# Four-layer residual stack (two RNNs, a mixture of experts, a modulated linear layer): two tables of step numbers, one for the weight splits on VectorE and one for the warming matmuls on TensorE, are rewritten

## The chip, the core and the metric

One core of a Trainium2 chip runs the whole program. The metric is the device time of one execution in microseconds (us). Three executions of the kernel before took 93.45, 93.23 and 105.02 us; the median is 93.45 us.

Engines are called as the profile calls them: PE is TensorE's matmuls, PEld its weight loads, DVE is VectorE, ACT is ScalarE, POOL is GpSimd, SP is SyncE, which issues most DMAs here.

## The reference, cut to what matters

`x` has 32 sequences of 32 time steps with 128 features. Four residual layers follow each other:

```python
# layers 1 and 2: a plain recurrent network, h_t = tanh(x_t @ Wx + b + h_{t-1} @ Wh), h_0 = cond
x = x + rnn(x, cond, Wx0, Wh0, b0)
x = x + rnn(x, cond, Wx1, Wh1, b1)
# layer 3: a shared expert and four routed experts, 128 -> 512 -> 128
out = 0
for e in range(4):
    out = out + w_be[:, e] * mask[e] * (gelu(x @ ew1[e] + eb1[e]) @ ew2[e] + eb2[e])
x = x + out + gelu(x @ sw1 + sb1) @ sw2 + sb2
# layer 4: a linear layer scaled by cond, its outputs normalised ("demod")
x = x + (x * ys) @ weight * d
```

`w_be` are gate weights (top 2 of 4) that come from means of `x` over time, and `mask` switches expert 1 off in the middle third of the time steps and expert 2 off in the first third.

## The kernel before, in words

Everything is kept feature-major (128 features on the partitions, time and sequence along the free axis), so each layer's matmul takes the layer before as it stands.

**Steps.** Each engine's program is written out by hand as one loop `for s in range(ALL_STEPS)`. Step s holds one step of the first RNN (s below 32: a matmul, L724, then a tanh on ACT, L320) and, six steps behind (`LAG = 6`), one of the second (L736, L324). Tables of step numbers say in which step each engine does its other work. Engines meet through semaphores only; on each engine the instructions stand in a fixed row and a waiting one holds up all behind it.

**RNN inputs.** Four time steps make a group. After group g of layer 1, in step 4g+3, DVE adds `x1T = xT + h1` (L446). TensorE multiplies that by the second input matrix (L713, `input_two`) ahead of layer 2's group g: in steps 5, 9 and 12 for g = 0, 1, 2 (`WX1_STEP`), in step 4g+6 from g = 3 on. DVE then forms `x2T = x1T + h2` (L455) for each finished group of layer 2, in steps 9, 13, ..., 37. Three sums over time for the gate follow it (L461).

**Experts.** The third layer is cut into 12 units (an expert and a range of time steps), each into four blocks of 128 hidden units. Block k has its "up" matmuls in step 11+2k (L757 or L759 to L761), gelu on ACT (L334), and its "down" matmuls in step 18+2k (L782 or L786 to L788). Units 0 and 1 and the last run in plain fp32. All others run as three fp32r products, for which weights, inputs and hidden values are split into a rounded part and a rest: `w_hi` (a cast) and `w_lo = w - w_hi` (a subtraction).

**The splits of the weights.** Each of the five experts (SHARED is number 4) has an up matrix and a down matrix of 128x512 values, and each matrix needs one cast and one subtraction on DVE: `split_up` (L391 to L396) and `split_down` (L398 to L403). They wait for the matrix's DMA and are called in the steps that `SPLIT_STEP` names, a pair (step of up, step of down) for each expert; `weight_rank`, the place in `SPLIT_ORDER`, is the count that TensorE waits for (`up_ready`, `dn_ready`).

```python
def split_up(e):
    dve.wait_ge(up_in[e], 16)
    nc.vector.tensor_copy(up_hi[:, e, :], up_raw[:, e, :]).then_inc(up_top, 1)
    dve.wait_ge(up_top, weight_rank[e] + 1)
    nc.vector.tensor_tensor(up_lo[:, e, :], up_raw[:, e, :], up_hi[:, e, :].bitcast(f32),
                            ALU.subtract).then_inc(up_ready, 1)
```

The inputs are split in two halves of 512 columns: `x_hi` (L467) and `x_lo` (L472). The second half needs the last x2T, of step 37; its rest is written in step 39, and block 16, the first of unit 4, in step 43, waits for it (`x2_ready` of 2).

**DMA.** SP issues the weights in `WEIGHT_ORDER` = SHARED, 0, 3, 1, 2, up before down. DVE's smaller jobs of the first 20 steps (`bias_col` L614, `s_eps` L428, the gate's inputs L409 to L412, the demod's first guess L433 and L434 and its three Newton rounds L438 to L440) stand in fixed steps too.

**Warming matmuls.** `keep_warm(n)` (L663 to L666) issues n bf16 matmuls of 128x512 on a constant into a PSUM bank that nobody reads. `WARM_STEP[s]` is how many in step s, behind the RNN's matmuls of the step.

Of the kernel before, what the change touches and what calls it, by code (L numbers as in the profile page):

```python
# [13 lines left out]
SHARED = E  # L14
# [28 lines left out]
WEIGHT_ORDER = [SHARED, 0, 3, 1, 2]  # L43

X_CHUNKS = [(0, 1, 0, None), (1, 2, 1, 1), (2, 4, 2, 3), (4, 8, 0, 4)]
SPLIT_ORDER = [SHARED, 3, 1, 0, 2]
SPLIT_STEP = {SHARED: (11, 13), 3: (17, 20), 1: (25, 27), 0: (29, 31), 2: (32, 34)}
WX0_STEP = {1: 2, 2: 6, 3: 10, 4: 14}
WX1_STEP = {0: 5, 1: 9, 2: 12}

# [2 lines left out]


WARM_START, WARM_WAIT = 7, 2
WARM_STEP = [2, 2, 1, 1, 0, 1, 0, 0, 1, 0, 1, 0, 1, 0, 1, 0]
LIST_STEP, DEMOD_STEP = 8, 7
PSUM_FROM = 15
PLAIN_UNITS = 2
# [8 lines left out]
def build(nc, x, cond, wx0, wh0, b0, wx1, wh1, b1, gate_w, gate_b, time_w, time_b,  # L68
# [4 lines left out]
    with ctx:  # L73
# [113 lines left out]
        def end_step(u):  # L187
            return FILL0 + 2 * (u * NB + NB - 1 + AHEAD) + 1

        early_units = [u for u in routed_units if end_step(u) < GATE_END]  # L190
        late_units = [u for u in routed_units if end_step(u) >= GATE_END]
        weight_rank = {e: i for i, e in enumerate(SPLIT_ORDER)}

# [174 lines left out]
        def _(dve):  # L368
# [22 lines left out]
# [7 lines that stand above are left out]
            def split_down(e):  # L398
                dve.wait_ge(dn_in[e], 16)
                nc.vector.tensor_copy(dn_hi[:, e, :, :], dn_raw[:, e, :, :]).then_inc(dn_top, 1)  # L400
                dve.wait_ge(dn_top, weight_rank[e] + 1)
                nc.vector.tensor_tensor(dn_lo[:, e, :, :], dn_raw[:, e, :, :], dn_hi[:, e, :, :].bitcast(f32),
                                        ALU.subtract).then_inc(dn_ready, 1)  # L403
# [65 lines left out]
            def x2_rest(h):  # L469
                cols = slice(h * N // 2, (h + 1) * N // 2)  # L470
                dve.wait_ge(x2_top, h + 1)
                nc.vector.tensor_tensor(x2_lo[:, cols], x2T[:, cols], x2_hi[:, cols].bitcast(f32),  # L472
                                        ALU.subtract).then_inc(x2_ready, 1)
# [129 lines left out]
            for s in range(ALL_STEPS):  # L603
# [24 lines left out]
                for h in range(2):  # L628
                    if s == X2_SPLIT[h]:
                        x2_round(h)  # L630
                    if s == X2_SPLIT[h] + 1:
                        x2_rest(h)
                for e in SPLIT_ORDER:
                    if SPLIT_STEP[e][0] == s:
                        split_up(e)
                    if SPLIT_STEP[e][1] == s:
                        split_down(e)
# [24 lines left out]
        def _(pe):  # L662
            def keep_warm(n, into=y_ps[0]):  # L663
                for _ in range(n):
                    nc.tensor.matmul(into[:].rearrange("p (r c) -> p r c", c=P), warm_src[:],  # L665
                                     warm_src[:].rearrange("p (r c) -> p r c", r=1).broadcast_to([P, 512 // P, P]), start=True, stop=True)  # L666
# [36 lines left out]
            def input_two(g):  # L703

                t = g * G
                if g == 0:
                    pe.wait_ge(wx1_in, 16)
                if g == 1:
                    pe.wait_ge(xT_ready, 3)
                if g >= 2:  # L710
                    pe.wait_ge(tanh2_done, t if g >= 3 else t - G)
                pe.wait_ge(x1_ready, g + 1)
                nc.tensor.matmul(rnn_view(1, t), wx1_sb[:], x1T[:, t * B:(t + G) * B], start=True, stop=False, skip_group_check=True)  # L713
# [111 lines left out]
            for s in range(ALL_STEPS):  # L825
# [10 lines left out]
                for g, at in WX1_STEP.items():  # L836
                    if s == at:
                        input_two(g)
                if s < len(WARM_STEP):
                    keep_warm(WARM_STEP[s])  # L840
                if s == LIST_STEP:
# [55 lines left out]
```

## Time and profile before

| what | value |
|---|---|
| three executions | 93.45, 93.23, 105.02 us |
| median | 93.45 us |
| the profiled execution | 93.77 us |
| its span, first to last instruction | 91.9 us |
| mean granted TensorE clock | 0.995 |
| PE busy | 84.8 us (92%), 494 instructions |
| DVE busy | 62.1 us (68%), 164 instructions |
| ACT busy | 59.0 us (64%), 146 instructions |
| POOL busy | 17.0 us (19%), 30 instructions |

The profiled execution is 0.32 us above the median. Of its 93.77 us, 1.9 us lie outside the span. PE's busy share says that it has hardly any pauses, not that it works at its peak, since matmuls are pipelined and their ends are modelled. Rows of a timeline overlap for the same reason: how fast an engine moves on is read from start to start of neighbouring rows, not from durations.

### The profile page before, as it was taken

What the parts mean: (1) busy time and instruction counts of PE and PEld (TensorE: products, weight loads), DVE (VectorE), ACT (ScalarE), POOL (GpSimd) and SP (SyncE); (2) the same over time, 40 slices, a digit from 0 to 9 for tenths busy, and PEclk for the clock granted to TensorE, in tenths of its full rate; (3) what the DMA queues carried; (4) which work ended last, traced back from release to release, by engine and by line L of the source; (5) the groups of instructions that cost most, each with busy time, mean ns of one, the idle gap of its engine ahead of it and who ended that gap; (6) DMA issues with size and microseconds to landing.
All of it is one profiled execution on the core that took longest, in us unless ns stands there. A gap on an engine that the chain in (4) does not pass through costs nothing.

```text
span 91.9 us, 1557 instructions
## 1 busy us (share of the span) xinstructions
PE 84.8 (92%) x494; PEld 70.5 (77%) x494; DVE 62.1 (68%) x164; ACT 59.0 (64%) x146; POOL 17.0 (19%) x30
## 2 busy tenths in 40 slices
PE   5999999999999999999799999999999999999800
PEld 1366889789999996878488898888888889999600
DVE  0022624999967999999985889674663848659820
ACT  0513466677776776555579989798988999923000
POOL 5870000000000000000000000199250233770000
PEclk9999999999999999999999999999999999999997
DMA  0585899300000000000000000000000000000221
GB/s 10 161 207 145 273 302 345 96 0 0 0 7 0 0 7 0 0 0 0 0 0 0 0 0 7 0 0 0 0 0 0 4 0 0 0 11 13 78 85 52
DMA packets 6246, 4.14 MB, mean 45 GB/s; under 512 B 515, under 2 KB 5566, under 8 KB 6238
## 3 DMA queue, kind: packets, MB, share of 16 engines
q1 hardware_dynamic: 5862, 3.82, 14.2%
q0 software_dynamic: 192, 0.14, 0.6%
q10 hardware_dynamic: 184, 0.08, 0.3%
q8 instruction: 4, 0.07, 0.3%
q14 instruction: 4, 0.03, 0.1%
HBM read 3.52 MB, written 0.52 MB: 44 GB/s over the span
## 4 chain that ended last, share of the span: by engine, by line
PE 89%; ACT 3%; DVE 1%; issue 1%; DVEq 0%
PE hid_ps L759 9%; PE y_ps L786 8%; PE hid_ps L761 8%; PE hid_ps L760 8%; PE y_ps L788 8%; PE y_ps L787 8%; PE y_ps L665 7%; PE rnn_ps L736 6%; PE rnn_ps L724 5%; PE hid_ps L757 5%; PE y_ps L782 4%; PE hid_ps L724 2%; PE rnn_ps L713 2%; ACT hid L334 2%; PE rnn_ps L701 2%; PE rnn_ps L799 1%
## 5 line engine op out<-in xcount | busy, mean ns | idle before, releaser
L487 DVE TENSOR_TENSOR hid_lo<-hid_ps,hid_hi 128x512 fp32r<-128x512 f32 (+3 forms) x29 | 17.5, 606 | 10.0 <-ACT hid_hi L339 9.5
L334 ACT ACTIVATE hid_ps<-hid_ps,bias_col 128x512 f32<-128x512 f32 (+3 forms) x29 | 17.3, 595 | 4.1 <-PE hid_ps L761 2.8
L339 ACT ACTIVATE hid_hi<-hid_ps 128x512 fp32r<-128x512 f32 (+3 forms) x29 | 15.4, 532 | 0.9
L759 PE MATMUL hid_ps<-x_hi,up_hi 128*128 128x512 f32 (+3 forms) x36 | 13.6, 378 | 0.7 <-issue 0.7
L786 PE MATMUL y_ps<-hid_hi,dn_hi 128*128 128x512 f32 (+3 forms) x36 | 13.6, 377 | 0.0
L334 ACT ACTIVATE hid<-hid_ps,bias_col 128x128 f32<-128x128 f32 (+4 forms) x19 | 9.4, 496 | 5.9 <-PE hid_ps L757 2.9
L761 PE MATMUL hid_ps<-x_hi,up_lo 128*128 128x512 f32 (+3 forms) x36 | 13.0, 360 | 0.0
L760 PE MATMUL hid_ps<-x_lo,up_hi 128*128 128x512 f32 (+3 forms) x36 | 13.0, 360 | 0.0
L787 PE MATMUL y_ps<-hid_hi,dn_lo 128*128 128x512 f32 (+3 forms) x36 | 12.9, 358 | 0.0
L788 PE MATMUL y_ps<-hid_lo,dn_hi 128*128 128x512 f32 (+3 forms) x36 | 12.9, 358 | 0.0
L320 ACT ACTIVATE h<-rnn_ps,cond_col 128x32 f32<-128x32 f32 x24 | 6.8, 285 | 7.7 <-PE rnn_ps L724 7.7
L736 PE MATMUL rnn_ps<-h,wh_sb 128*128 128x32 f32 x56 | 10.4, 268 | 0.4 <-ACT h L324 0.4
L285 POOL TENSOR_TENSOR w_ys<-w_bc,ysT 128x32 f32<-128x32 f32 x1 | 0.3, 257 | 53.1 <-DVE w_bc L656 53.1
L736 PEld LDWEIGHTS rnn_ps<-h,wh_sb 128*128 128x128 f32 x56 | 8.5, 190 | 1.5 <-ACT h L324 1.2
L724 PEld LDWEIGHTS rnn_ps<-h,wh_sb 128*128 128x128 f32 x48 | 7.6, 189 | 2.1 <-ACT h L320 1.3
L665 PE MATMUL y_ps<-warm_src 128*128 128x512 bf16 x20 | 8.1, 491 | 1.1 <-DVE warm_src L369 1.1
L324 ACT ACTIVATE h<-rnn_ps,cond_col 128x32 f32<-128x32 f32 x28 | 8.0, 286 | 1.3 <-PE rnn_ps L736 1.2
L724 PE MATMUL rnn_ps<-h,wh_sb 128*128 128x32 f32 x48 | 8.6, 261 | 0.2 <-ACT h L320 0.2
L759 PEld LDWEIGHTS hid_ps<-x_hi,up_hi 128*128 128x128 f32 x36 | 6.8, 188 | 2.0 <-issue 1.1
L280 POOL TENSOR_TENSOR mix<-mix,wy 128x512 f32<-128x512 f32 (+2 forms) x5 | 5.8, 1151 | 10.5 <-DVE wy L519 7.3
L761 PEld LDWEIGHTS hid_ps<-x_hi,up_lo 128*128 128x128 f32 x36 | 6.8, 188 | 0.9
L788 PEld LDWEIGHTS y_ps<-hid_lo,dn_hi 128*128 128x128 f32 x36 | 6.8, 188 | 0.9
(142 smaller groups left out, 145.8 us busy)
## 6 DMA issues: line engine op xcount, KB each, us to landing
up_raw<-in_L_cond_ew SPq DMA_DIRECT2D x4, 256.0 KB, 5.9
dn_raw<-in_L_cond_ew SPq DMA_DIRECT2D x4, 256.0 KB, 5.8
out<-o_sb SPq DMA_DIRECT2D x7, 64.0 KB
x_tok<-in_x SPq DMA_DIRECT2D x4, 96.0 KB, 2.9
up_raw<-in_L_cond_sw SPq DMA_DIRECT2D x1, 256.0 KB, 2.7
dn_raw<-in_L_cond_sw SPq DMA_DIRECT2D x1, 256.0 KB, 3.1
x_tok<-in_x SPq DMA_DIRECT2D x2, 64.0 KB
wh_sb<-in_L_cond_Wh SPq DMA_DIRECT2D x2, 64.0 KB, 2.9
```

Of the source, the lines that this page charges most:

```text
L334: nc.scalar.activation(gelu_out(k, n), hid_ps[k % HPS][:, 0:n], ACT.Gelu_apprx_tanh, bias=bias_col[:, e * NB + j:e * NB + j + 1]).then_inc ...
L339: nc.scalar.activation(hid_hi[:, k % HB, 0:n], gelu_out(k, n), ACT.Identity).then_inc(hid_top_act, 1)
L487: nc.vector.tensor_tensor(hid_lo[:, k % HB, 0:n], gelu_out(k, n), hid_hi[:, k % HB, 0:n].bitcast(f32), ALU.subtract).then_inc(hid_ready, 1)
L665: nc.tensor.matmul(into[:].rearrange("p (r c) -> p r c", c=P), warm_src[:], warm_src[:].rearrange("p (r c) -> p r c", r=1).broadcast_to([P ...
L724: nc.tensor.matmul(rnn_view(0, t)[:, t % G, :], wh0_sb[:], h1[:, t, :], start=False, stop=True, skip_group_check=True).then_inc(pre1_ready, 1)
L736: nc.tensor.matmul(rnn_view(1, t)[:, t % G, :], wh1_sb[:], h2[:, t, :], start=False, stop=True, skip_group_check=True).then_inc(pre2_ready, 1)
L759: nc.tensor.matmul(o, up_hi[:, e, w], x2_hi[:, c0:c0 + n], start=True, stop=False)
L760: nc.tensor.matmul(o, up_hi[:, e, w], x2_lo[:, c0:c0 + n], start=False, stop=False)
L761: nc.tensor.matmul(o, up_lo[:, e, w], x2_hi[:, c0:c0 + n], start=False, stop=True).then_inc(hid_mm, 1)
L786: nc.tensor.matmul(o, dn_hi[:, e, j, :], h_hi, start=j == 0, stop=False)
L787: nc.tensor.matmul(o, dn_lo[:, e, j, :], h_hi, start=False, stop=False)
L788: last = nc.tensor.matmul(o, dn_hi[:, e, j, :], h_lo, start=False, stop=j == NB - 1)
```

## The change

It gives the splits other steps and another order, which is now the one in which the weights are issued by SP, and sets two entries of `WARM_STEP` from 0 to 1, those of steps 7 and 13. The entry of step 12 is 1 in both tables.

```diff
-SPLIT_ORDER = [SHARED, 3, 1, 0, 2]
-SPLIT_STEP = {SHARED: (11, 13), 3: (17, 20), 1: (25, 27), 0: (29, 31), 2: (32, 34)}
+SPLIT_ORDER = [SHARED, 0, 3, 1, 2]
+SPLIT_STEP = {SHARED: (8, 10), 0: (12, 13), 3: (15, 17), 1: (19, 21), 2: (25, 27)}
...
-WARM_STEP = [2, 2, 1, 1, 0, 1, 0, 0, 1, 0, 1, 0, 1, 0, 1, 0]
+WARM_STEP = [2, 2, 1, 1, 0, 1, 0, 1, 1, 0, 1, 0, 1, 1, 1, 0]
```

The order on ACT, POOL and SP is the same as before. On DVE, steps 8 to 11 now read as follows (the number behind `up_in` and `dn_in` is the expert, 4 being SHARED):

```order
 L614 COPY bias_col<-hid_ps 128x25 [waits list_ps]
 L428 TENSOR_SCALAR s_eps<-y_ps 128x128 [waits demod_ps]
+L393 CAST up_hi<-up_raw 128x512 [waits up_in4]
+L395 TENSOR_TENSOR up_lo<-up_raw,up_hi 128x512 [waits up_top]
 L455 TENSOR_TENSOR x2T<-x1T,h 128x128 [waits x1_ready,tanh2_done]
+L400 CAST dn_hi<-dn_raw 128x512 [waits dn_in4]
+L402 TENSOR_TENSOR dn_lo<-dn_raw,dn_hi 128x512 [waits dn_top]
 L446 TENSOR_TENSOR x1T<-xT,h 128x128 [waits xT_ready,tanh1_done]
 L409 TENSOR_SCALAR sig<-sig 128x32 [waits sig_tanh,gate_in]
```

Both splits of SHARED, which stood behind this x1T (the one of group 2), now stand ahead of it; the x2T is that of group 0.

On DVE, steps 17 to 21, around the x1T of group 4 (the L446 of this piece):

```order
+L400 CAST dn_hi<-dn_raw 128x512 [waits dn_in3]
+L402 TENSOR_TENSOR dn_lo<-dn_raw,dn_hi 128x512 [waits dn_top]
 L438 TENSOR_TENSOR newton<-demod 128x128 [waits demod_ready]
 L439 SCALAR_TENSOR_TENSOR newton<-newton,s_eps 128x128 [waits prep]
 L440 SCALAR_TENSOR_TENSOR demod<-newton,demod 128x128 [waits prep]
 L446 TENSOR_TENSOR x1T<-xT,h 128x128 [waits xT_ready,tanh1_done]
-L400 CAST dn_hi<-dn_raw 128x512 [waits dn_in3]
+L393 CAST up_hi<-up_raw 128x512 [waits up_in1]
+L395 TENSOR_TENSOR up_lo<-up_raw,up_hi 128x512 [waits up_top]
```

Ahead of this x1T stood three splits before (SHARED up and down, expert 3 up); now there are six (SHARED, 0 and 3, up and down). In steps 28 to 34, where experts 0 and 2 were split between the splits of the hidden values (L483, L487), no split of a weight is left.

On PE, step 13 (the last row is the RNN matmul of step 14):

```order
 L724 MATMUL hid_ps<-h,wh_sb 128x32
 L736 MATMUL hid_ps<-h,wh_sb 128x32
+L665 MATMUL y_ps<-warm_src 128x512
 L757 MATMUL hid_ps<-x2T,up_raw 128x128
 L724 MATMUL hid_ps<-h,wh_sb 128x32
```

The warming matmul stands between the two RNN matmuls of the step and block 1's up matmul. The other added one stands in the same way in step 7, ahead of the demod matmul (L851).

## Rows read from the trace of the kernel before

**Rows 1.** The page: granted TensorE clock in 40 slices, and the chain by engine.
```profile
PEclk9999999999999999999999999999999999999997
PE 89%; ACT 3%; DVE 1%; issue 1%; DVEq 0%
```
**Rows 2.** Waits of PE: who waited for whom, us in total, times, longest.
```profile
PE hid_ps L759 <- issue: 0.7, 1, 0.7
```
**Rows 3.** Timeline of PE, block 16's first matmul: start, length, [idle before <-releaser].
```profile
44.59 0.48 PE L759 MATMUL hid_ps<-x_hi,up_hi 128*128 128x512 f32 x1 [0.67 <-issue]
```
**Rows 4.** Timeline of DVE, steps 35 to 39.
```profile
39.92 0.42 DVE L483 CAST hid_hi<-hid 128x512 fp32r<-128x512 f32 x1
...
40.98 0.28 DVE L455 TENSOR_TENSOR x2T<-x1T,h 128x128 f32<-128x128 f32 x1
...
43.80 0.68 DVE L472 TENSOR_TENSOR x_lo<-x2T,x_hi 128x512 fp32r<-128x512 f32 x1
```
**Rows 5.** Stretches: length; busy PE, PEld, DVE, ACT, POOL; PEclk, DMA share, GB/s.
```profile
15.37:23.78 8.41, 8.26 (x64) 7.45 (x63) 7.96 (x28) 6.27 (x24) 0.00 (x0) 1.00 0.19 55
...
28.64:46.70 18.06, 17.03 (x102) 14.07 (x102) 17.55 (x40) 11.54 (x31) 0.00 (x0) 1.00 0.00 1
```
**Rows 6.** Timeline of PE, steps 12 to 14, and group 4's L713 in step 22.
```profile
15.86 0.47 PE L713 MATMUL rnn_ps<-x1T,wx_sb 128*128 128x128 f32 x2
16.16 0.38 PE L665 MATMUL y_ps<-warm_src 128*128 128x512 bf16 x1
16.38 0.30 PE L724 MATMUL hid_ps<-h,wh_sb 128*128 128x32 f32 x2
16.52 0.39 PE L736 MATMUL hid_ps<-h,wh_sb 128*128 128x32 f32 x2
...
17.06 0.41 PE L724 MATMUL hid_ps<-h,wh_sb 128*128 128x32 f32 x2
17.30 0.39 PE L736 MATMUL rnn_ps<-h,wh_sb 128*128 128x32 f32 x2
...
24.68 0.47 PE L713 MATMUL rnn_ps<-x1T,wx_sb 128*128 128x128 f32 x2
```
**Rows 7.** Timeline of DVE, steps 8 to 12.
```profile
13.14 0.28 DVE L428 TENSOR_SCALAR s_eps<-y_ps 128x128 f32<-128x128 f32 x1
13.92 0.29 DVE L455 TENSOR_TENSOR x2T<-x1T,h 128x128 f32<-128x128 f32 x1 [0.50 <-ACT h L324]
15.37 0.29 DVE L446 TENSOR_TENSOR x1T<-xT,h 128x128 f32<-128x128 f32 x1 [1.15 <-ACT h L320]
15.58 0.17 DVE L409 TENSOR_SCALAR sig<-sig 128x32 f32<-128x32 f32 x1
...
16.04 0.42 DVE L393 CAST up_hi<-up_raw 128x512 fp32r<-128x512 f32 x1
16.49 0.69 DVE L395 TENSOR_TENSOR up_lo<-up_raw,up_hi 128x512 fp32r<-128x512 f32 x1
17.10 0.22 DVE L433 TENSOR_SCALAR newton<-s_eps 128x128 int32<-128x128 int32 x1
```
**Rows 8.** SP's issues: SHARED's up weights, expert 0's down weights.
```profile
7.04 0.35 SPq L241 DMA_DIRECT2D up_raw<-in_L_cond_sw  x1
...
8.45 0.43 SPq L242 DMA_DIRECT2D dn_raw<-in_L_cond_ew  x1
```
**Rows 9.** From issue to landing, us: SHARED's up weights; all five down weights.
```profile
up_raw<-in_L_cond_sw SPq DMA_DIRECT2D x1, 256.0 KB, 2.7
...
DMA to landing us min/median/max: 3.1/5.7/6.5
```
**Rows 10.** Timeline of DVE: the x1T of group 4, step 19.
```profile
23.78 0.28 DVE L446 TENSOR_TENSOR x1T<-xT,h 128x128 f32<-128x128 f32 x1
```
**Rows 11.** Timeline of ACT: gelu of block 12, then layer 2's last tanh.
```profile
38.68 0.69 ACT L334 ACTIVATE hid<-hid_ps,bias_col 128x512 f32<-128x512 f32 x1 [0.50 <-PE hid_ps L761]
...
40.05 0.29 ACT L324 ACTIVATE h<-rnn_ps,cond_col 128x32 f32<-128x32 f32 x1 [0.50 <-PE rnn_ps L736]
```

## The prediction

> **What bounds the kernel now.** I read the clock and the chain on the page first, then TensorE's waits, then the timelines around each wait and each moved piece. The granted clock is full (9, the 2.4 GHz level) in all slices but the last, and 89% of the chain that ended last is PE [rows 1]. So a microsecond counts only if PE loses or gains it. PE's waits name one that is worth something: 0.7 us in front of L759 [rows 2], which is block 16's first up matmul at 44.59 [rows 3]. Its "issue" label hides the cause: the block needs the second half of x_lo, which DVE writes at 43.80 for 0.68 us, so until 44.48, and the matmul starts 0.11 us after that [rows 3, 4]. DVE is late there because it is full: 17.55 busy us of 18.06 from 28.64 on [rows 5], with six splits of weights among the hidden values' splits. It is full earlier too, 7.96 of 8.41 us from 15.37 to 23.78 [rows 5]. PE starts block 16 at 44.59 whatever else is free, and from there on it goes through with hardly a wait. So a change of block 16's start is a change of the end.
>
> **The two warming matmuls.** The table keeps step 12's matmul and adds steps 7 and 13, so nothing is taken out "in place"; this is two more. One moves PE on by 0.22 us (16.16 to 16.38 [rows 6]). Part of this comes back at the next RNN matmul: where PE waits for the tanh, its pair takes 0.24 us (17.06 to 17.30), and where PE arrives after the tanh, with the weights loaded, 0.14 (16.38 to 16.52) [rows 6]. That gives 0.12 us for each, between 0 (all under the tanh) and 0.22 (nothing given back). The clock is full already in this execution, so nothing is bought with it.
>
> **SHARED's splits, steps 8 and 10.** A split is 1.06 us of DVE (16.04 to 17.10), a small add of 128 columns 0.21 (15.37 to 15.58) [rows 7]. The weights are there: SHARED's up lands at 7.04 + 2.7 = 9.74 us, and expert 0's down, the tightest of the others, by 8.45 + 6.5 = 14.95 at the latest, while DVE comes to it at 18 [rows 8, 9]. No wait on a DMA is added. DVE is free after s_eps at 13.14 + 0.21 = 13.35, which the first warming matmul makes 13.47. Then: split to 14.53, x2T of group 0 to 14.74, split to 15.80, x1T of group 2 from 15.80 to 16.09 where it started at 15.37 [rows 7]. L713 can follow 0.11 us later, at 16.20, against 15.86 before [rows 6]: 0.34 us late, of which 0.12 is the warming matmul's. With the second one PE runs 0.46 us late from step 14 on.
>
> **Expert 0 and 3 ahead of group 4's x1T.** Here VectorE has no pause left to fill. Three more splits than before stand ahead of this x1T (0 up, 0 down, 3 down): 3 x 1.06 = 3.18 us. What they find are the two pauses before 15.37: 13.35 to 13.92 and 14.13 to 15.37, together 1.81 us [rows 7]; behind that DVE was full [rows 5]. So the x1T comes 3.18 - 1.81 + 0.12 = 1.49 us later, at 25.27 for 23.78 [rows 10], and ends at 25.55. Its L713 is queued in step 22, was at 24.68 [rows 6] and had 24.68 - 0.11 - 24.06 = 0.51 us of slack. It now starts at 25.66: 0.98 us late. Everything behind it on PE is held up, layer 1's own matmuls too. The 0.46 us from above is not added to this, since DVE sets the time. The tanh of layer 1 is done by then, so the next pair is again 0.10 us shorter. PE is 0.88 us late. Later groups I take as in time, because only one split stands between most of their x1T's, all weights are done in step 27, and DVE then has pauses again.
>
> A rule speaks for more delay. The rows show DVE starting the next independent job 0.21 us after an add that is listed with 0.29 us, so neighbours overlap [rows 7]. The Trainium skill, "VectorE: DVE Perf Modes", section "Terms", has a flush after each operation before the next can issue. If nothing overlapped, a split would be 0.42 + 0.69 = 1.11 us and the pauses 0.50 + 1.15 = 1.65 [rows 7], so the x1T would be 3.33 - 1.65 + 0.12 = 1.80 us late, 0.31 more. The rows are of this kernel, and I go by them.
>
> **What comes back at block 16.** Four splits leave the stretch in which DVE was full; x2T of the last group no longer waits for them. Block 12's gelu ends at 39.37, 0.88 us later 40.25, and DVE, free by then, splits its hidden values until 41.31 (39.92 to 40.98 is 1.06 [rows 4, 11]). The last tanh ends at 40.34 + 0.88 = 41.22 [rows 11], so x2T starts at 41.31, 0.33 us later than before. From x2T to the end of x_lo it is the same jobs, 40.98 to 44.48 [rows 4], and block 16 starts at 44.92, against 44.59 before. PE is free at 43.92 + 0.88 = 44.80, so 0.12 us of the 0.67 us wait is left. Of 0.88 us, 0.55 are given back.
>
> **Sum.** +0.33 us. The profiled execution took 93.77, so 94.10 of its kind; it stood 0.32 above the median of 93.45, which becomes 93.78, rounded 93.8.
>
> **Rivals.**
> 1. *The pauses suffice.* If the x1T of group 4 comes within its slack of 0.51 us plus what PE is late by itself, only the warming matmuls cost (0.24), and x2T goes back to its tanh at 40.34 from 40.98: -0.64 + 0.24 = -0.40, 93.05 us. For it: the slack and PE's own 0.46 cover 0.97 of the 1.49. Against it: the missing 0.5, which none of the rows gives. 0.22.
> 2. *The delay stays.* The late L713 shifts everything, later groups are late too (each x1T behind a split of 1.06), and x2T keeps behind the hidden values: the 0.98 is not given back, 94.4; with the 0.31 of no overlap 94.7. For it: DVE's backlog begins early and its total work is the same. Against it: the stretch from 28.64 loses 4 x 1.06 us. 0.15.
> 3. *Slower: the clock falls.* PE now pauses in step 22 for about half a microsecond, in front of L713. It decides if the granted clock then drops to the 1.2 GHz level. A pause of 0.67 us at 43.92 left it at 9 [rows 1, 3], which speaks against. The price has no row; from below it is anything over 2%, from above the one execution at 105.02, 11.6 us over the median, whose cause is not known. 0.06. The Trainium skill, "TensorE: Matmul & The Clock Gate", section "What's actually happening", has the throttled clock as the default, which activity releases; by that the two added matmuls would guard the clock as well as delay the work.
>
> **Numbers.** My forecast has 0.55, the rivals 0.22, 0.15 and 0.06, and 0.02 are left over. Two per cent, 1.9 us, is about what a measurement can tell from no change: below 91.6 is faster, above 95.3 slower. Only the clock and mishaps not named reach these: slower 0.08, faster 0.03, within 0.89. The range goes from rival 1 with free warming matmuls (93.45 - 0.64 = 92.8) to rival 2 at 94.7 with 0.2 of spread between runs (93.23 to 93.45): 92.8 to 94.9.
>
> **What would show it.** In the profile after: two more L665 rows; DVE without a pause from 13.3 to about 25; the x1T of group 2 at 15.8 and that of group 4 near 25.3, with PE's idle time in front of L713 in step 22; DVE's pauses, now for gelu or tanh, from 31 on; PE's wait in front of block 16 near 0.1 us for 0.67. The forecast is wrong if group 4's L713 finds its x1T ready, if block 16 still waits 0.5 us or more, or if the clock row shows less than 9 before the end.

## The result and the profile after

The changed kernel took 94.63 us in the median of its five executions against 93.38. The ratio of the executions at full clock is 1.0094, 95% interval 1.0051 to 1.0136. That is slower by 0.5 to 1.3 us and less than the two per cent that were set as the bound of "no change". A second measurement of the same kernel beside other runs of the kernel before gave 1.0058 (1.0025 to 1.0090). Some executions of every kernel here, 2 of 5 of the changed kernel and of the kernel before 1 of 5 and, in later groups, from 2 of 29 to 13 of 29, show the granted clock at its 1.2 GHz level for part of the span and are 6 to 14 us longer; the ratios leave them out, with three at full clock that are over 1.5% longer than the fastest of their kernel.

The profiled execution took 94.63 us, with a span of 92.8. The page of the kernel after has this chain by engine:

```profile
PE 77%; DVE 12%; issue 4%; ACT 2%; DVEq 0%
```

DVE, 1% of the chain before [rows 1], is 12% now: the chain runs through its splits. PE's waits after, in us: total, times, longest.

```profile
PE rnn_ps L713 <- DVE x1T L446: 0.5, 1, 0.5
...
PE hid_ps L759 <- issue: 0.2, 1, 0.2
```

PE has a wait of 0.5 us for an x1T that it did not have, and the one in front of block 16, 0.7 us [rows 2], is down to 0.2.

DVE's timeline after, from step 8 on: start, length, what it wrote.

```profile
13.23 0.28 DVE L428 TENSOR_SCALAR s_eps<-y_ps 128x128 f32<-128x128 f32 x1
13.43 0.42 DVE L393 CAST up_hi<-up_raw 128x512 fp32r<-128x512 f32 x1
13.88 0.69 DVE L395 TENSOR_TENSOR up_lo<-up_raw,up_hi 128x512 fp32r<-128x512 f32 x1
14.49 0.28 DVE L455 TENSOR_TENSOR x2T<-x1T,h 128x128 f32<-128x128 f32 x1
...
15.75 0.28 DVE L446 TENSOR_TENSOR x1T<-xT,h 128x128 f32<-128x128 f32 x1
...
25.23 0.28 DVE L446 TENSOR_TENSOR x1T<-xT,h 128x128 f32<-128x128 f32 x1
```

The pauses of 0.50 and 1.15 us [rows 7] are filled. Group 2's x1T starts at 15.75 for 15.37, group 4's at 25.23 for 23.78 [rows 10]. PE's timeline after shows who pays:

```profile
16.19 0.46 PE L713 MATMUL rnn_ps<-x1T,wx_sb 128*128 128x128 f32 x2
...
25.66 0.46 PE L713 MATMUL rnn_ps<-x1T,wx_sb 128*128 128x128 f32 x2 [0.48 <-DVE x1T L446]
...
45.06 0.47 PE L759 MATMUL hid_ps<-x_hi,up_hi 128*128 128x512 f32 x1 [0.17 <-issue]
...
87.19 0.44 PE L806 MATMUL hid_ps<-ident,mix 128*128 128x128 f32 x2
```

Against rows 6 and 3 the two L713 are 0.33 and 0.98 us later, and block 16 0.47. The first matmuls of an execution do not come at the same time in each: group 0's L713 stood at 9.87 before and 9.94 after, and between 9.36 and 11.53 in the profiles below. So from here on places on PE are counted from that L713, one execution against another:

| kernel | L713, group 2 | L713, group 4 | block 16 | last L806 | ratio of times (95%) |
|---|---|---|---|---|---|
| before | 5.99 | 14.81 | 34.72 | 76.89 | 1 |
| after | 6.25 | 15.72 | 35.12 | 77.25 | 1.0094 (1.0051 to 1.0136) |
| after_again | 6.24 | 15.72 | 35.12 | 77.26 | 1.0058 (1.0025 to 1.0090) |
| splits_only | 6.23 | 15.70 | 35.06 | 77.23 | 1.0047 (1.0012 to 1.0082) |
| warm_only | 6.00 | 14.84 | 34.76 | 76.92 | 1.0023 (0.9991 to 1.0056) |
| one_more_ahead | 6.25 | 16.79 | low clock | low clock | 1.0160 (1.0113 to 1.0207) |
| shared_early | 6.23 | 15.04 | 34.95 | 77.12 | 1.0050 (1.0006 to 1.0094) |
| exp0_late | 6.24 | low clock | low clock | low clock | 1.0092 (1.0059 to 1.0124) |
| late_0_2 | 5.98 | 14.80 | 34.18 | 77.84 | 1.0124 (1.0076 to 1.0171) |
| late_2 | 5.99 | low clock | low clock | low clock | 0.9987 (0.9942 to 1.0032) |
| fixed | 6.24 | 15.12 | 34.48 | 76.95 | 1.0027 (0.9978 to 1.0076) |
| one_fits | 5.99 | 14.81 | 34.22 | 76.39 | 0.9962 (0.9933 to 0.9991) |
| one_fits_warm | 6.00 | 14.84 | 34.22 | 76.38 | 0.9985 (0.9962 to 1.0007) |

("Low clock": a place behind the fall of the granted clock in that profile, which cannot be set against the others.) After: 0.26 us late at group 2, 0.91 at group 4, 0.40 at block 16, 0.36 at the last matmul. Of the 0.9 us by which the two spans differ, 0.36 lie between these two matmuls and 0.07 ahead of them. The rest, about 0.5 us, lies behind the last matmul, in the last output's way out: from the start of the last L806 to the end of the span it is 5.1 us before and 5.6 after. In after_again it is 5.0, and in the other ten profiles between 4.9 and 5.5, so the change is not shown to cause it.

### The profile page after: what moved, and what is told of

Its sections match the earlier page's. It is cut to its first block, busy times and chain, and to the rows that moved or that the text cites. A ratio compares the mean times of both kernels' runs of the same rounds, so it can differ in the third digit from the quotient of the medians.

```text
span 92.8 us, 1561 instructions
## 1 busy us (share of the span) xinstructions
PE 85.1 (92%) x496; PEld 70.8 (76%) x496; DVE 62.2 (67%) x164; ACT 59.1 (64%) x146; POOL 17.0 (18%) x30
## 4 chain that ended last, share of the span: by engine, by line
PE 77%; DVE 12%; issue 4%; ACT 2%; DVEq 0%
PE hid_ps L759 9%; PE y_ps L786 8%; PE hid_ps L761 8%; PE hid_ps L760 8%; PE y_ps L787 7%; PE y_ps L788 7%; PE y_ps L665 7%; PE rnn_ps L736 4%; PE y_ps L782 4%; PE rnn_ps L724 3%; PE hid_ps L757 3%; PE rnn_ps L713 2%; DVE dn_lo L402 2%; PE rnn_ps L799 1%; ACT hid L334 1%
## 5 line engine op out<-in xcount | busy, mean ns | idle before, releaser
L487 DVE TENSOR_TENSOR hid_lo<-hid_ps,hid_hi 128x512 fp32r<-128x512 f32 (+3 forms) x29 | 17.5, 606 | 9.9 <-ACT hid_hi L339 9.5
L786 PE MATMUL y_ps<-hid_hi,dn_hi 128*128 128x512 f32 (+3 forms) x36 | 13.5, 376 | 0.0
L788 PE MATMUL y_ps<-hid_lo,dn_hi 128*128 128x512 f32 (+3 forms) x36 | 12.9, 358 | 0.0
L665 PE MATMUL y_ps<-warm_src 128*128 128x512 bf16 x22 | 8.8, 480 | 1.1 <-DVE warm_src L369 1.1
L786 PEld LDWEIGHTS y_ps<-hid_hi,dn_hi 128*128 128x128 f32 x36 | 6.8, 188 | 0.9
```

What stands on the lines that cost most here:

```text
L487: nc.vector.tensor_tensor(hid_lo[:, k % HB, 0:n], gelu_out(k, n), hid_hi[:, k % HB, 0:n].bitcast(f32), ALU.subtract).then_inc(hid_ready, 1)
L786: nc.tensor.matmul(o, dn_hi[:, e, j, :], h_hi, start=j == 0, stop=False)
L788: last = nc.tensor.matmul(o, dn_hi[:, e, j, :], h_lo, start=False, stop=j == NB - 1)
```

## The experiments

Theory A is the prediction's: the x1T of group 4 stands behind three more splits, and part of the delay comes back at block 16. Theory B: the two added matmuls cost the time. Theory C: the difference is chance at the end.

### The change once more, and its two halves

after_again is the changed kernel itself. 

> The changed kernel once more, as the yardstick of this group of runs. Theory A (the x1T of group 4 stands behind three more splits, PE waits for it in step 22, and part of that comes back at block 16): group 4's L713 again near 25.7 us, block 16 near 45.1, last matmul 0.4 us later than before; time 0.4 to 0.9 us over before. Theory B (the two added warming matmuls cost the time, the splits do nothing): the same time. Theory C (the end of the output's transfer differs by chance): the stretch from the last matmul to the end of the span differs from the 5.2 us of the first profile.

splits_only is the changed kernel with this edit:

```diff
-WARM_STEP = [2, 2, 1, 1, 0, 1, 0, 1, 1, 0, 1, 0, 1, 1, 1, 0]
+WARM_STEP = [2, 2, 1, 1, 0, 1, 0, 0, 1, 0, 1, 0, 1, 0, 1, 0]
```

> The new split steps with the old warming matmuls. Theory A: the x1T of group 4 only 0.1 us earlier than in the changed kernel, so group 4's L713 near 25.55 us, block 16 near 44.95, and 0.1 us off the time, so still 0.3 to 0.8 us over before. Theory B: back to the time of before, a gain of 0.24 us or more on the changed kernel.

warm_only is the kernel before with this:

```diff
-WARM_STEP = [2, 2, 1, 1, 0, 1, 0, 0, 1, 0, 1, 0, 1, 0, 1, 0]
+WARM_STEP = [2, 2, 1, 1, 0, 1, 0, 1, 1, 0, 1, 0, 1, 1, 1, 0]
```

> The old split steps with the two added warming matmuls. Theory A: 0.12 us each on PE, which nothing covers here, block 16 and the end 0.2 us later than before. Theory B: the whole 0.4 to 0.9 us.

The splits alone give 0.34 us at the last matmul, the whole change 0.36, the warming matmuls alone 0.03. By these places theory B falls, and so does the prediction's price of 0.12 us for a warming matmul. The times do not separate the two halves, since their intervals overlap. (In the profile of warm_only, of 95.41 us, group 0's L713 comes 1.66 us later than before; its places count from there.) Step 7 in the profile of the kernel before, then of warm_only.

```profile
11.67 0.47 PE L851 MATMUL y_ps<-w_sq,ys_sq 128*128 128x128 f32 x2
11.99 0.41 PE L724 MATMUL rnn_ps<-h,wh_sb 128*128 128x32 f32 x2
12.23 0.39 PE L736 MATMUL rnn_ps<-h,wh_sb 128*128 128x32 f32 x2
```

```profile
13.33 0.38 PE L665 MATMUL y_ps<-warm_src 128*128 128x512 bf16 x1
13.54 0.38 PE L851 MATMUL y_ps<-w_sq,ys_sq 128*128 128x128 f32 x2
13.77 0.31 PE L724 MATMUL rnn_ps<-h,wh_sb 128*128 128x32 f32 x2
13.91 0.39 PE L736 MATMUL rnn_ps<-h,wh_sb 128*128 128x32 f32 x2
```

The warming matmul takes 0.21 us from start to start. The pair behind it (L851) then takes 0.23 us to the next start where it took 0.32, and the RNN's pair behind that 0.14 for 0.24. The weight loads of these two pairs now start 0.21 and 0.11 us ahead of their matmuls; before it was 0.03 and 0.01. 0.21 - 0.09 - 0.10 leaves 0.02.

### One split more in front of the same x1T

```diff
-SPLIT_STEP = {SHARED: (8, 10), 0: (12, 13), 3: (15, 17), 1: (19, 21), 2: (25, 27)}
+SPLIT_STEP = {SHARED: (8, 10), 0: (12, 13), 3: (15, 17), 1: (18, 21), 2: (25, 27)}
```

> The changed kernel with one split more ahead of group 4's x1T: expert 1's up split in step 18 for 19. Theory A: the x1T 1.06 us later (26.3), group 4's L713 near 26.7 us, and 0.9 to 1.0 us more in the end than the changed kernel, so 1.3 to 1.9 over before. Theory B, or a delay that the later steps absorb: no more than 0.2 us over the changed kernel.

PE's timeline in its profile, group 4's L713:

```profile
27.32 0.77 PE L713 MATMUL rnn_ps<-x1T,wx_sb 128*128 128x128 f32 x2 [1.54 <-DVE x1T L446]
```

The wait grows from 0.48 to 1.54 us, by the 1.06 of one split, and L713 comes 1.07 us later than in the changed kernel (16.79 for 15.72). Its times stand 1.6% above before where the changed kernel's stood 0.6 and 0.9%, 0.6 to 1.0 us more. L713 is now 1.98 us later than before; less the 0.51 that block 16's wait took up in the changed kernel, this would be 1.5 us at the end, and 1.6% is 1.5 us. So one more split in front of this x1T reaches the end nearly whole, as far as the intervals can tell: theory A, and not theory C.

### SHARED's splits alone

```diff
-SPLIT_STEP = {SHARED: (11, 13), 3: (17, 20), 1: (25, 27), 0: (29, 31), 2: (32, 34)}
+SPLIT_STEP = {SHARED: (8, 10), 3: (17, 20), 1: (25, 27), 0: (29, 31), 2: (32, 34)}
```

> The kernel before with SHARED's splits in steps 8 and 10 for 11 and 13, all else as before. It measures group 2's late x1T by itself. Theory A: L713 of group 2 0.3 us later, and since block 16 waits for DVE behind the same tanh, 0.3 us more at the end (ratio 1.002 to 1.005). Rival (RNN and DVE take it up): no change.

0.24 us late at group 2's L713, and the same 0.23 at group 4's, at block 16 and at the last matmul. Nothing takes it up. In the changed kernel this loss is inside the 0.91 us of group 4, since DVE's delay sets the time there.

### Expert 0 out of the way: two placements that failed, and why

exp0_late is the changed kernel with

```diff
-SPLIT_ORDER = [SHARED, 0, 3, 1, 2]
-SPLIT_STEP = {SHARED: (8, 10), 0: (12, 13), 3: (15, 17), 1: (19, 21), 2: (25, 27)}
+SPLIT_ORDER = [SHARED, 3, 1, 2, 0]
+SPLIT_STEP = {SHARED: (8, 10), 3: (15, 17), 1: (19, 21), 2: (25, 27), 0: (45, 49)}
```

> The changed kernel with expert 0's two splits taken out of steps 12 and 13 and put into steps 45 and 49 (its first split use is step 59). Theory A: two splits fewer ahead of group 4's x1T, 2.1 us, so it no longer is late, PE does not wait in front of group 4's L713; group 2's L713 in step 12 is still 0.3 us late; block 16 near 44.3 and the time 0.2 to 0.4 us under before. Theory B: as the changed kernel, 0.4 to 0.9 over before.

late_0_2 is the kernel before with the splits of 0 and 2 moved to the same late steps:

```diff
-SPLIT_STEP = {SHARED: (11, 13), 3: (17, 20), 1: (25, 27), 0: (29, 31), 2: (32, 34)}
+SPLIT_STEP = {SHARED: (11, 13), 3: (17, 20), 1: (25, 27), 0: (45, 49), 2: (53, 61)}
```

> The kernel before with only the late splits moved: expert 0 from steps 29 and 31 to 45 and 49, expert 2 from 32 and 34 to 53 and 61, everything earlier as before. It tests the gain at block 16 by itself. Theory A: group 4's x1T as before; block 12's hidden split right after its gelu, x2T of the last group at 40.46 us for 40.98, block 16 at 44.07 for 44.59, and 0.5 us under before. Rival (the moved splits now hold up the hidden splits of steps 45 to 61, which PE waits for): no gain or a loss, with PE's waits in front of L786.

Both are slower than before, by 0.9 and 1.2%; for exp0_late that is not what was expected, and for late_0_2 the rival is what came. late_0_2 shows the place. Its block 16 comes 0.54 us earlier (34.18 for 34.72), as the block 16 step says. Behind it PE loses 1.5 us: from block 16 to the last matmul it takes 43.66 us for 42.17. DVE, then PE, in its profile:

```profile
54.11 0.42 DVE L393 CAST up_hi<-up_raw 128x512 fp32r<-128x512 f32 x1
54.56 0.69 DVE L395 TENSOR_TENSOR up_lo<-up_raw,up_hi 128x512 fp32r<-128x512 f32 x1
55.17 0.48 DVE L487 TENSOR_TENSOR hid_lo<-hid_ps,hid_hi 128x320 fp32r<-128x320 f32 x1
...
56.67 0.28 DVE L583 TENSOR_TENSOR w_diag<-ident,gt 32x128 f32<-32x128 f32 x1
56.88 0.47 DVE L487 TENSOR_TENSOR hid_lo<-hid_ps,hid_hi 128x320 fp32r<-128x320 f32 x1
```

```profile
57.40 0.41 PE L786 MATMUL y_ps<-hid_hi,dn_hi 128*128 128x320 f32 x1 [0.29 <-DVE hid_lo L487]
```

Between 47 and 59 us DVE already has the gate's small chained jobs beside the hidden values. Three splits more fill it, hid_lo falls behind gelu, and PE stands in front of L786, four times between 52.9 and 57.4 us; the view marks only the last of these waits, of 0.29 us. exp0_late, with two splits in this stretch, shows the same place, as its clock is full again from 48.6 us on. DVE, then PE:

```profile
64.32 0.68 DVE L487 TENSOR_TENSOR hid_lo<-hid_ps,hid_hi 128x512 fp32r<-128x512 f32 x1
```

```profile
65.06 0.50 PE L786 MATMUL y_ps<-hid_hi,dn_hi 128*128 128x512 f32 x1
```

This L786 and the one at 66.49 come late, and from block 16 (55.92) to the last matmul it takes 42.83 us for 42.17. Ahead of block 16 it has as many splits, in the same steps, as the run called fixed below, where block 16 comes 0.24 us early. By these two profiles the last matmul would be some 0.4 us late, an estimate; the time says 0.6 to 1.2.

late_2 moves expert 2 alone, behind the gate:

```diff
-SPLIT_STEP = {SHARED: (11, 13), 3: (17, 20), 1: (25, 27), 0: (29, 31), 2: (32, 34)}
+SPLIT_STEP = {SHARED: (11, 13), 3: (17, 20), 1: (25, 27), 0: (29, 31), 2: (65, 69)}
```

> The kernel before with expert 2's two splits alone moved, from steps 32 and 34 to 65 and 69, behind the gate's jobs on DVE. In late_0_2 block 16 came 0.53 us earlier as expected, but later DVE had to do splits, hidden values and the gate at once, and PE lost 1.5 us between 52 and 58 us. Theory A, mended by that: here nothing is added to that stretch, so the gain at block 16 stays to the end, 0.5 us under before (ratio 0.994 to 0.996), and PE shows no wait in front of L786 or L867. Rival (any split moved behind step 43 costs PE as much as it gave): no gain.

fixed is the changed kernel without two of the splits in front of group 4's x1T, and with expert 2 in those steps:

```diff
-SPLIT_ORDER = [SHARED, 0, 3, 1, 2]
-SPLIT_STEP = {SHARED: (8, 10), 0: (12, 13), 3: (15, 17), 1: (19, 21), 2: (25, 27)}
+SPLIT_ORDER = [SHARED, 3, 1, 0, 2]
+SPLIT_STEP = {SHARED: (8, 10), 3: (15, 17), 1: (19, 21), 0: (25, 27), 2: (65, 69)}
```

> The changed kernel with expert 0 behind experts 3 and 1, in steps 25 and 27, and expert 2 in 65 and 69: two splits fewer ahead of group 4's x1T, and no split of a weight in the stretch of the gate. Theory A: PE does not wait for group 4's x1T, only for group 2's (0.3 us, SHARED's splits in steps 8 and 10); block 16 0.2 us earlier than before, time 0.1 to 0.4 us under before. Rival (the splits of SHARED in steps 8 and 10 or the warming matmuls make up the loss): as the changed kernel, 0.4 to 0.9 us over.

late_2's ratio holds no change, and its half microsecond is not shown. Its profile, at full clock from 48.2 us on, takes 42.42 us from block 16 to the last matmul, so 0.25 us are lost there. fixed does what was expected up to block 16: PE's list of waits has no x1T any more, group 4's L713 is 0.31 us late for 0.91 (0.25 of it from group 2, as in shared_early), and block 16 0.24 us early. Taking expert 0 away from there removes the wait, so that is the cause. From block 16 to the end it loses 0.30 us (42.47 for 42.17). DVE and POOL in its profile:

```profile
60.68 0.42 DVE L393 CAST up_hi<-up_raw 128x512 fp32r<-128x512 f32 x1
61.14 1.66 DVE L395 TENSOR_TENSOR up_lo<-up_raw,up_hi 128x512 fp32r<-128x512 f32 x1
...
64.37 1.25 DVE L402 TENSOR_TENSOR dn_lo<-dn_raw,dn_hi 128x512 fp32r<-128x512 f32 x1
```

```profile
60.75 1.50 POOL L291 TENSOR_TENSOR y_sb<-y_sb,w_bc 128x512 f32<-128x512 f32 x1
62.33 1.62 POOL L280 TENSOR_TENSOR mix<-mix,y_sb 128x512 f32<-128x512 f32 x1
64.03 1.04 POOL L280 TENSOR_TENSOR mix<-mix,wy 128x320 f32<-128x320 f32 x1
```

The two subtractions take 1.66 and 1.25 us where every other split's takes 0.69. They are the only splits that run beside POOL's adds and products. The hidden values' L487 of 128x512, whose first operand is then in PSUM, runs beside the same POOL work in every kernel and takes 0.67 to 0.69. Of the 0.30 us, 0.27 are lost in front of one L786, at 63.45, whose hid_lo stands behind the 1.66. late_2, with expert 2 in the same steps, has the same four lengths, 1.66 and 1.25 on DVE and 1.50 and 1.62 on POOL, and loses 0.27 us at the same L786.

### A placement by the measured pauses

```diff
-SPLIT_STEP = {SHARED: (11, 13), 3: (17, 20), 1: (25, 27), 0: (29, 31), 2: (32, 34)}
+SPLIT_STEP = {SHARED: (9, 11), 3: (13, 17), 1: (20, 23), 0: (25, 27), 2: (29, 31)}
```

is one_fits, against the kernel before. 

> A placement by the measured pauses, with the warming matmuls of the kernel before: one split alone in front of group 2's x1T (SHARED up, step 9, behind group 0's x2T: 14.13 + 1.06 = 15.19 us, before the tanh at 15.35 releases the x1T), then SHARED down 11, expert 3 in 13 and 17, 1 in 20 and 23, 0 in 25 and 27, 2 in 29 and 31, so that no split of a weight stands behind step 31 and none runs beside POOL's work. Theory A: no L713 is late, and x2T of the last group starts half a microsecond earlier; block 16 and the last matmul 0.5 us earlier than before, counted from group 0's L713; ratio 0.993 to 0.997. Rival (the late splits were not what kept block 16 back, or an x1T is late after all): block 16 where it was.

one_fits_warm adds the changed kernel's `WARM_STEP`. 

> The same split steps with the two added warming matmuls. By the profile of warm_only they move PE by 0.03 us together: the last matmul within 0.1 us of one_fits, counted from group 0's L713. By the price of the prediction (0.12 us each): 0.24 us later.

DVE and PE in the profile of one_fits:

```profile
14.36 0.29 DVE L455 TENSOR_TENSOR x2T<-x1T,h 128x128 f32<-128x128 f32 x1 [0.50 <-ACT h L324]
14.57 0.42 DVE L393 CAST up_hi<-up_raw 128x512 fp32r<-128x512 f32 x1
15.03 0.69 DVE L395 TENSOR_TENSOR up_lo<-up_raw,up_hi 128x512 fp32r<-128x512 f32 x1
15.81 0.29 DVE L446 TENSOR_TENSOR x1T<-xT,h 128x128 f32<-128x128 f32 x1
...
40.91 0.28 DVE L455 TENSOR_TENSOR x2T<-x1T,h 128x128 f32<-128x128 f32 x1
```

```profile
44.53 0.47 PE L759 MATMUL hid_ps<-x_hi,up_hi 128*128 128x512 f32 x1 [0.17 <-issue]
```

One split in the long pause leaves group 2's x1T in its time (L713 at 5.99, as before), and group 4's too (14.81). Block 16 and the last matmul are 0.50 us earlier than before, and the ratio is 0.9962 (0.9933 to 0.9991). This version is faster than both kernels, if by little. With the two warming matmuls the last matmul differs by 0.01 us, but the ratio's interval then holds 1: the gain shows in the places, and in the times only just.

## Why the prediction held, and where its steps failed

- **The delay of group 4's x1T** was the right mechanism and nearly the right size: 25.27 was predicted and 25.23 measured, L713 at 25.66 and 25.66. That they meet so closely is luck in part. Counted from group 0's L713 the x1T is 1.38 us late (15.29 for 13.91), which is, to 0.01, the forecast's 1.49 without the 0.12 of a warming matmul, and 0.07 more come from a later start of that execution. L713 is 0.91 us late by this count. The pitch from start to start was what the sum had to be made of: with the listed durations the x1T would have been forecast 0.31 us later. After too, DVE starts the next operation before the last one's listed end: s_eps at 13.23 with 0.28 is followed by a split at 13.43. The Trainium skill, "VectorE: DVE Perf Modes", section "Terms", has the pipe empty before the next operation issues; a sum of listed durations made from it would have missed by that 0.31.
- **Group 2's x1T** was predicted at 15.80 and came at 15.75, by the count 0.31 us late: the forecast 0.43 without the 0.12. shared_early measured it alone, 0.23 us at the last matmul.
- **The warming matmuls failed as a term**: 0.12 us each was forecast, and both together cost 0.03. Only the RNN's pair was credited with loaded weights; the pair directly behind the warming matmul saves as much again. The first one's 0.12 stands in the delay of group 4's x1T and so in the sum. The second one's did not reach it, because DVE's delay covers PE's own in step 22. Rival 1, which counts on PE being 0.46 us late by itself there, had even less ground for it.
- **The pair behind group 4's L713** was to win back 0.10 us and leave PE 0.88 late. It did not: counted, group 5's L713 is still 0.91 us late (19.49 for 18.58), and PE just ahead of block 16 0.90. This 0.10 and the 0.12 of the warming matmul nearly cancel, so it is luck that the sum comes so close to the profile.
- **What comes back at block 16**: 0.55 us was forecast and 0.51 measured (0.91 to 0.40). ACT's gelu of block 12, then DVE:

```profile
39.65 0.69 ACT L334 ACTIVATE hid<-hid_ps,bias_col 128x512 f32<-128x512 f32 x1 [0.50 <-PE hid_ps L761]
```

```profile
40.37 0.43 DVE L483 CAST hid_hi<-hid 128x512 fp32r<-128x512 f32 x1 [1.20 <-PE y_ps L788]
...
41.44 0.28 DVE L455 TENSOR_TENSOR x2T<-x1T,h 128x128 f32<-128x128 f32 x1
```

  The split also waits for its buffer, block 8's, and the view names block 8's last down matmul (L788), whose modelled end is 40.36. But the gelu ends at 40.34, and the split starts 0.03 us behind it, as the split before it does (38.21, behind a gelu that ends at 38.18). So the release that the prediction named fits, and a wait for PE is not shown. DVE's pause of 1.20 us there also shows that its backlog was gone.
- **The sum** was +0.33 us. The profile has +0.36 at the last matmul, and the two measurements of time +0.9 (0.5 to 1.3) and +0.5 us (0.2 to 0.8). The second holds 0.36, the first does not; its profile has the half microsecond behind the last matmul. Why the end of the output took longer in those executions was not tried. Rival 2's 94.4 us is nearer to the first measurement than the forecast's 93.8, but its mechanism is not what happened, as 0.51 us did come back at block 16.
- **Rival 3, the clock,** did not decide here: a pause of 0.48 us in front of L713 left it full in two profiles of the changed kernel. It does fall in three other profiles. In late_2 and exp0_late that is at about 21 us, ahead of step 22 and with PE busy for all of 20 to 23 us, so this pause is not needed. The page of late_2, in 40 slices of 2.6 us:

```profile
PEclk9999999955555555556999999999999999999999
```

  In one_more_ahead it falls at 27 us, right behind PE's pause of 1.54 us there. Whether a pause of that length brings it about, or only coincides, stays open: the kernel before, whose profile has no such pause, also has an execution at 105.02 us, and no run took the clock apart.

## What to carry to other kernels

A pause on an engine is worth what fits into it before the next job that somebody waits for. Add up jobs by start-to-start pitch up to that job, not over the stretch: here one split of 1.06 us fitted into a pause of 1.24 us, and two did not. Where work is moved out of one full stretch, look in the stretch it moves to for chains that are already there (the gate) and for another engine that reads the same memory (POOL), and compare kernels by places counted from a common early instruction when the effect is smaller than the spread of whole executions.

## What the runs showed of the hardware

- A DVE subtraction of two operands in SBUF took 1.66 and 1.25 us for 0.69 beside POOL's elementwise operations, and POOL's product of 128x512 took 1.50 for 1.30; the cast just before the first, beside a POOL operation for most of its time, kept its 0.42, and subtractions with one operand in PSUM took 0.67 to 0.69. The Trainium skill, "SBUF — State Buffer", section "Who interferes with whom", has a DVE instruction with two SBUF inputs contend with a GpSimd instruction that reads SBUF; the rows agree. It calls the ports that the two share an exclusive lock; here both became longer, POOL's product too, which had started first (60.75, for 61.14 on DVE). No run isolated this; two profiles show it with the same lengths.
- A bf16 matmul of 128x512 put between fp32 pairs of a recurrent stretch cost 0.02 us of 0.21 (warm_only, step 7): the weight loads of the two pairs behind it start 0.21 and 0.11 us ahead of their matmuls for 0.03 and 0.01, and the pairs take 0.09 and 0.10 us less.
- In late_2 and exp0_late the granted clock went from full to the 1.2 GHz level at about 21 us, in the stretch of recurrent matmuls, with PE busy for all of 20 to 21 us, and came back at about 48. What set it off was not found.
